# Cross-attention with a gated cell: the last 512 queries finished in two pieces of 256, with other banks, counts, instructions and engines

### What does this kernel compute?

```python
# x (1,1024,128), ctx_768 (1,6404,96)
q, k, v = norm(x) @ Wq, ctx @ Wk, ctx @ Wv               # 8 heads of 64
x = x + softmax(q k^T / 8) v @ Wo + bo
y = norm(x)                                              # layer norm over 128
f, i = sigmoid(y @ wf.T + c0 @ uf.T + bf), sigmoid(y @ wi.T + c0 @ ui.T + bi)
g = tanh(y @ wc.T + c0 @ uc.T + bc)
c = f * c0 + i * g
out = x + tanh(y @ wo.T + c @ uo.T + bo)
```

### What was edited?

Behind the last group, the second half is worked in two pieces of 256 queries, each with its own PSUM banks and semaphores, and the pieces are interleaved on every engine. The mean and variance of its layer norm come from VectorE's statistics instructions (two of each per piece), the power stays on GpSimd, and subtraction and scaling are one instruction for each tile. The three gate products of the first half stand between the last three products with V instead of behind them. The first half's cell is computed by GpSimd instead of VectorE. Its second-half counterpart fuses the multiplication by the state with the sum. The result of the second half is stored in two transfers.

```diff
...
+PART = QG // 2
...
+        heads_bank = [bank, scb[1]]
+        y_bank = [acc, bank]
+        rows_bank = [scb[2], scb[3]]
+        turned_bank = [scb[1], bank]
+        gates_bank = [[acc, scb[2], mxb[0], scb[1]], [scb[3], mxb[1], acc, bank]]
+        hrows_bank = [mxb[0], scb[2]]
...
-            for half in range(HALVES):
-                sp.wait_ge(res_done, half + 1)
-                sp.dma_start(out[0].rearrange("(n p) d -> p n d", p=P)[:, half * QT:(half + 1) * QT, :],
-                             res[half]).then_inc(stored, 16)
-            sp.wait_ge(stored, 16 * HALVES)
+            rows = out[0].rearrange("(n p) d -> p n d", p=P)
+            sp.wait_ge(res_done, 1)
+            sp.dma_start(rows[:, 0:QT, :], res[0]).then_inc(stored, 16)
+            for p in range(2):
+                sp.wait_ge(res_done, p + 2)
+                sp.dma_start(rows[:, QT + 2 * p:QT + 2 * p + 2, :],
+                             res[1][:, 2 * p:2 * p + 2, :]).then_inc(stored, 16)
+            sp.wait_ge(stored, 16 * 3)
...
-            inverse_root(QT, 2 * QT, x1_step, LN_STEPS + 2)
+            pool.wait_ge(gate_done, 1)
+            pool.tensor_scalar(fT[0], fT[0], cols[:, 5:6], None, ALU.mult).then_inc(cell_step, 1)
+            pool.wait_ge(gate_done, 3)
+            pool.tensor_tensor(iT[0], iT[0], gT[0], ALU.mult).then_inc(cell_step, 1)
+            pool.wait_ge(cell_step, 2)
+            pool.tensor_tensor(cT[0], fT[0], iT[0], ALU.add).then_inc(cell_step, 1)
+            for p in range(2):
+                pool.wait_ge(last_x1[p], 6)
+                root = row_mean[:, 2 * p:2 * p + 2, 1]
+                pool.tensor_tensor(root, root, stat[:, 3, 0:2], ALU.pow).then_inc(last_x1[p], 1)
...
-            p_times_v(N_STEPS - 2)
-            p_times_v(N_STEPS - 1)
+            def last_heads(p):
+                pe.wait_ge(last_div, 2 + p)
+                pe.transpose(heads_bank[p][:, 0:P], o_norm[:, 2 * p:2 * p + 2, :].rearrange("p a d -> p (a d)"),
+                             ident[:, :]).then_inc(last_turned, 1)
...
+            def last_gate_products(p, w):
+                b, q = gates_bank[p][w][:, 0:PART], queries_in(p)
+                pe.matmul(b, gateT_hi[:, w, :], xn2_hi[1][:, q], start=True, stop=False)
+                pe.matmul(b, gateT_lo[:, w, :], xn2_hi[1][:, q], start=False, stop=False)
+                return pe.matmul(b, gateT_hi[:, w, :], xn2_lo[1][:, q], start=False, stop=w < 3)
...
             pe.wait_ge(xn2_kept, 2)
-            pe.wait_ge(x1_step, 1)
             gate(0, 0, mxb[0])
             gate(0, 1, mxb[1])
+            p_times_v(N_STEPS - 2)
+            pe.wait_ge(p_ready, N_STEPS - 1)
+            gate(0, 2, scb[0])
+            p_times_v(N_STEPS - 1)
             pe.wait_ge(p_ready, N_STEPS)
-            gate(0, 2, scb[0])
-            turn_heads(GROUPS_OF_QUERIES - 1)
-            out_product(GROUPS_OF_QUERIES - 1)
-            output_rows(1, scb[1])
-
-            def gate_o_state(half, b):
-
-                pe.wait_ge(cell_step, 3 * (half + 1))
-                pe.matmul(b, uoT[:, :], cT[half], start=False, stop=True).then_inc(o_ready, 1)
-
-            def hidden_rows(half, b):
-                pe.wait_ge(h_done, half + 1)
-                for k in range(QT):
-                    m = pe.transpose(b[:, k * P:(k + 1) * P], hT[half][:, k * P:(k + 1) * P], ident[:, :])
-                m.then_inc(h_rows, 1)
-
+            pe.wait_ge(bank_free, USE["Y", GROUPS_OF_QUERIES - 2] + 1)
+            last_heads(0)
+            last_heads(1)
+            pe.wait_ge(gate_done, 2)
+            times_normalised(0, 3, mxb[1], False)
+            last_output(0)
+            last_output(1)
+            last_output_rows(0)
+            last_output_rows(1)
+            pe.wait_ge(cell_step, 3)
+            pe.matmul(mxb[1], uoT[:, :], cT[0], start=False, stop=True).then_inc(o_ready, 1)
+            last_normalised_turned(0)
+            last_normalised_turned(1)
+            for p in range(2):
+                pe.wait_ge(last_xlo, p + 1)
+                if p == 1:
+                    pe.wait_ge(h_done, 1)
+                    pe.wait_ge(last_gated, 1)
+                for w in range(3):
+                    last_gate_products(p, w).then_inc(last_gate, 1)
+                last_gate_products(p, 3)
             pe.wait_ge(gate_done, 3)
-            times_normalised(0, 3, mxb[1], False)
-            normalised_turned(1, scb[2])
-            gate_o_state(0, mxb[1])
-            pe.wait_ge(xn2_kept, 4)
-            pe.wait_ge(fin_step, 2 * GROUPS_OF_QUERIES)
-            gate(1, 0, acc[:, :])
-            gate(1, 1, spare_bank)
-            gate(1, 2, mxb[0])
-            times_normalised(1, 3, scb[1], False)
-            hidden_rows(0, scb[0])
-            gate_o_state(1, scb[1])
-            hidden_rows(1, scb[2])
+            for k in range(QT):
+                m = pe.transpose(scb[0][:, k * P:(k + 1) * P], hT[0][:, k * P:(k + 1) * P], ident[:, :])
+            m.then_inc(h_rows, 1)
+            last_gate_o_state(0)
+            last_gate_o_state(1)
+            last_hidden_rows(0)
+            last_hidden_rows(1)
...
             act.wait_ge(gate_step, 2)
-            heads_high(GROUPS_OF_QUERIES - 1)
             gate(0, 0, mxb[0])
             gate(0, 1, mxb[1][:, :])
+            last_heads_high(0)
+            last_heads_high(1)
             gate(0, 2, scb[0])
+            hidden(0, mxb[1][:, :])
             act.wait_ge(pv_done, N_STEPS)
-            normalised(1, scb[2])
-            hidden(0, mxb[1][:, :])
-            gate(1, 0, acc[:, :])
-            gate(1, 1, spare_bank)
-            gate(1, 2, mxb[0])
-            hidden(1, scb[1])
+            last_normalised(0)
+            last_normalised(1)
+            last_gates(0)
+            last_gates(1)
+            last_hidden(0)
+            last_hidden(1)
...
-            def cell(half):
-
-                dve.wait_ge(gate_done, 3 * half + 1)
-                dve.tensor_scalar(fT[half], fT[half], cols[:, 5:6], None, ALU.mult).then_inc(cell_step, 1)
-                dve.wait_ge(gate_done, 3 * half + 3)
-                dve.tensor_tensor(iT[half], iT[half], gT[half], ALU.mult).then_inc(cell_step, 1)
-                dve.wait_ge(cell_step, 3 * half + 2)
-                dve.tensor_tensor(cT[half], fT[half], iT[half], ALU.add).then_inc(cell_step, 1)
...
+            def last_divide():
+                dve.wait_ge(pv_done, N_STEPS)
+                dve.reciprocal(rden[:, :], acc4[:, :, DH]).then_inc(last_div, 1)
+                dve.wait_ge(last_div, 1)
+                for p in range(2):
+                    two = slice(2 * p, 2 * p + 2)
+                    dve.tensor_tensor(o_norm[:, two, :], acc4[:, two, 0:DH],
+                                      rden[:, two].rearrange("p (n a) -> p n a", a=1).broadcast_to([P, 2, DH]),
+                                      ALU.mult).then_inc(last_div, 1)
...
+            def last_residual(p):
+
+                dve.wait_ge(last_rows, p + 1)
+                n = slice(QT + 2 * p, QT + 2 * p + 2)
+                dve.tensor_tensor(x1[:, n, :], rows_bank[p][:, 0:PART].rearrange("p (n d) -> p n d", d=DM),
+                                  x_late[:, n, :], ALU.add).then_inc(last_x1[p], 1)
+                dve.wait_ge(last_x1[p], 1)
+                for k in tiles_in(p):
+                    dve.bn_stats(row_stats[:, k - QT, :], x1[:, k, :]).then_inc(last_x1[p], 1)
+                dve.wait_ge(last_x1[p], 3)
+                for k in tiles_in(p):
+                    dve.bn_aggr(row_mean[:, k - QT, :], row_stats[:, k - QT, :]).then_inc(last_x1[p], 1)
+                dve.wait_ge(last_x1[p], 5)
+                root = row_mean[:, 2 * p:2 * p + 2, 1]
+                dve.tensor_scalar(root, root, EPS, None, ALU.add).then_inc(last_x1[p], 1)
+
+            def last_norm(p):
+                dve.wait_ge(last_x1[p], 7)
+                for k in tiles_in(p):
+                    dve.tensor_scalar(xc[:, k, :], x1[:, k, :], row_mean[:, k - QT, 0:1], row_mean[:, k - QT, 1:2],
+                                      ALU.subtract, ALU.mult).then_inc(last_x1[p], 1)
...
+            def last_cells(p):
+                q = queries_in(p)
+                dve.wait_ge(last_gated, 3 * p + 3)
+                dve.tensor_tensor(iT[1][:, q], iT[1][:, q], gT[1][:, q], ALU.mult).then_inc(last_cell, 1)
+                dve.wait_ge(last_cell, 2 * p + 1)
+                dve.scalar_tensor_tensor(cT[1][:, q], fT[1][:, q], cols[:, 5:6], iT[1][:, q], ALU.mult,
+                                         ALU.add).then_inc(last_cell, 1)
...
-            divide(GROUPS_OF_QUERIES - 1)
-            heads_low(GROUPS_OF_QUERIES - 1)
-            add_output(GROUPS_OF_QUERIES - 1)
-            residual(1, scb[1])
-            layer_norm(x1, xc, sq2[1], QT, 2 * QT, x1_step, LN_STEPS + 2)
-            cell(0)
-            residual_end(1)
-            normalised_low(1, scb[2])
-            cell(1)
+            last_divide()
+            last_heads_low(0)
```

(128 more changed lines are left out.)

### Where does the old version spend its time?

How to read it: one execution, slowest core, us unless ns; L and a number is a source line. 1 busy time by engine, 2 the same in 40 slices (tenths; PEclk the granted TensorE clock), 3 DMA queues, 4 the chain that set the end, 5 groups by cost and what they waited for, 6 DMA issues and landing times.

```text
span 922.1 us, 31410 instructions
## 1 busy us (share of the span) xinstructions
PE 881.2 (96%) x14381; PEld 535.1 (58%) x14413; DVE 602.6 (65%) x635; ACT 706.9 (77%) x797; POOL 825.6 (90%) x466
## 2 busy tenths in 40 slices
PE   6998999999999999999999999999999999999974
PEld 4334666666566665666566665666566566666551
DVE  4976667676766667676776666676767667673414
ACT  5987878787787878787877877787877878777753
POOL 6698998999899989999999999999899998999980
PEclk8999999999999999999999999999999999999997
DMA  8000000000000000000000000000000000000000
GB/s 208 1 1 2 2 2 2 3 2 2 2 2 2 2 2 2 2 3 2 2 2 2 2 3 2 2 2 2 2 2 2 2 3 5 22 2 2 2 2 23
DMA packets 8012, 7.86 MB, mean 9 GB/s; under 512 B 1416, under 2 KB 6792, under 8 KB 7880
## 3 DMA queue, kind: packets, MB, share of 16 engines
q1 hardware_dynamic: 7448, 4.67, 2.1%
q10 hardware_dynamic: 432, 1.18, 0.4%
HBM read 5.33 MB, written 0.52 MB: 6 GB/s over the span
## 4 chain that ended last, share of the span: by engine, by line
PE 70%; POOL 19%; DVE 7%; ACT 3%; issue 1%; DMA 1%; DVEq 0%; ACTq 0%; POOLq 0%
PE sc L670 21%; POOL prob_lo L441 17%; PE accs L704 10%; PE mx L519 9%; PE accs L706 8%; PE accs L709 8%; DVE part_max L1142 4%; PE sc L690 4%; PE accs L503 2%; POOL V L394 1%; PE accs L505 1%; PE accs L507 1%; ACT prob L962 1%; DVE o_norm L1244 1%; PE accs L743 1%
## 5 line engine op out<-in xcount | busy, mean ns | idle before, releaser
L441 POOL TENSOR_TENSOR prob_lo<-prob 128x1024 bf16<-128x1024 f32 (+1 forms) x416 | 763.2, 1865 | 54.4 <-ACT prob L962 52.1
L1142 DVE TENSOR_REDUCE part_max<-mx 128x1 f32<-128x1024 f32 x368 | 450.1, 1223 | 223.6 <-PE mx L519 223.2
L962 ACT ACTIVATE prob<-sc 128x1024 f32<-128x1024 f32 (+1 forms) x416 | 396.9, 1006 | 139.2 <-PE sc L690 139.1
L704 PE MATMUL accs<-V,prob 128*128 128x65 bf16 x3264 | 306.2, 193 | 10.6 <-POOL prob_lo L441 8.4
L706 PE MATMUL accs<-V,prob 128*128 128x64 bf16 x3264 | 304.2, 194 | 0.0
L704 PEld LDWEIGHTS accs<-V,prob 128*128 128x128 bf16 x3264 | 228.1, 98 | 65.8 <-issue 33.5
L670 PE MATMUL sc<-q_hi,K 64*128 64x512 bf16 (+1 forms) x1664 | 245.3, 373 | 0.0
L706 PEld LDWEIGHTS accs<-V,prob 128*128 128x128 bf16 x3264 | 232.2, 97 | 0.0
L709 PE MATMUL accs<-V,prob_lo 128*128 128x65 bf16 x3264 | 231.2, 193 | 0.0
L980 ACT CAST sc<-shift 128x1024 f32<-128x1024 bf16 x192 | 188.4, 981 | 6.1
L670 PE MATMUL sc<-q_lo,K 64*128 64x512 bf16 (+1 forms) x832 | 156.7, 373 | 0.0
(11 more groups left out here) (211 smaller groups left out, 497.6 us busy)
## 6 DMA issues: line engine op xcount, KB each, us to landing
V<-in_ctx_dram ACTq DMA_DIRECT2D x3, 384.0 KB, 6.6
V<-in_ctx_dram SPq DMA_DIRECT2D x3, 384.0 KB, 8.5
V<-in_x_dram SPq DMA_DIRECT2D x2, 256.0 KB, 7.5
K<-in_L_xattn_Wo_dram SPq DMA_DIRECT2D x2, 256.0 KB, 9.7
ctx_lo<-in_x_dram SPq DMA_DIRECT2D x1, 512.0 KB, 4.4
V<-in_L_xattn_Wq_dram SPq DMA_DIRECT2D x1, 256.0 KB, 7.8
out_dram<-xnT_lo SPq DMA_DIRECT2D x1, 256.0 KB, 2.3
out_dram<-V SPq DMA_DIRECT2D x1, 256.0 KB, 2.3
```

The source lines that it names most:

```text
L441: pool.tensor_tensor(prob_lo[:, s, :], prob[:, s, :], prob_hi[:, s, :], ALU.subtract).then_inc(lo_pool, 1)
L704: pe.matmul(acc4[:, qt, :], hi, V[:, off:off + DH + 1], start=t == 0 and qt == 0, stop=False, skip_group_check=True)
L962: act.activation(p, sc[step % 2][:, :, 0:score_columns(step)], ACT.Exp, scale=SCALE).then_inc(p_ready, 1)
L1142: return dve.tensor_reduce(part_max[:, qts[0], piece:piece + 1], b[:, :, :], AX.XY, ALU.max)
```

### How fast was the old version?

| | before |
|---|---|
| time, median of 3 (lowest to highest) | 924.51 us (920.71 to 924.87) |
| the profiled execution: its own time | 923.93 us |
| the profiled execution: span | 922.1 us |
| mean granted TensorE clock | 0.989 of full speed |
| busy TensorE / GpSimd / ScalarE / VectorE | 96% / 90% / 77% / 65% of the span |
| last bf16 low part of the probabilities ends (GpSimd) | 895.54 us |
| last product with V ends, by the chain of waits | 896.13 us |
| last result on VectorE ends | 919.42 us |

### What was expected?

The tail was taken as bound by operations handed from engine to engine, no engine full. Terms -0.75 -1.05 -1.3 -2.4 -0.6 -1.35 sum to -7.45 us, less 0.3 for the clock: 917.4 us, range 914.5 to 920.6.

### Faster or slower?

The kernel now needs 0.7% less time.

| | before | after |
|---|---|---|
| time, median (lowest to highest) of 7 runs each | 923.57 us (920.71 to 927.34) | 917.77 us (916.79 to 919.00) |
| ratio after / before, 95% interval | | 0.993 (0.9915 to 0.9945) |
| the profiled execution: own time, span | 923.93, 922.1 us | 918.74, 916.9 us |
| mean granted TensorE clock | 0.989 | 0.987 |
| last low part on GpSimd ends | 895.54 us | 896.96 us |

A forecast was written before the change was run, and what follows sets the result against it.

The forecast's parts named there:

- the gates: Second half's gate products in the tail: left at 3.3 us, no change forecast.
- the turning: Turning and splitting until the first gate product (908.50 to 911.40): 2.85 us become 0.45, piece one passing under piece two.
- the output gate: Tail from the output gate to the result: 3.3 us become 1.95.
- the cell: Second half's cell in the tail: 1.45 us become 0.85.
- two smaller terms: Last low part to the turned heads, forecast -0.75 us, and heads to rows of the output, forecast -1.05 us.
- the layer norm: Residual and layer norm (902.18 to 908.50): 6.3 us become 5.0 up to the second piece; each piece pays a 1.17 us power.
- the last store: Store at the end of the tail: keeps its 2.7 us.
- 1.94 less 0.6 and 0.55: 1.94 us of gate products leave the heads' path; last product with V 0.6 us later, 0.55 us of division open.
- heads to rows: From turned heads to rows of the output (898.07 to 902.18): 4.1 us become 3.05.
- The gates moved ahead: First half's gate products move into TensorE's waits for GpSimd before the last product with V: net -0.75 us.
- The clock: Products at a lower clock after longer idle stretches of TensorE: 0.3 us taken off the gain.
- The way to a slower kernel: First half's GpSimd cell ahead of powers and turning: at 4 us per instruction, end 5 us later; slower's chance 0.03.

The follow-up runs named there:

- the pieces alone: Changed kernel keeping the two pieces, but first gates behind the products with V, first half's cell on VectorE, former layer norm: 922.57 us, ratio 0.9972.

### Why the prediction held, and which of its terms did not

The forecast was 917.4 us, with 914.5 to 920.6 as the range; the kernel took 917.77 against 923.57 us (ratio 0.993, 0.9915 to 0.9945). The forecast is 924.51 us, the median of the first three executions before, less 7.15 us. Over seven executions each the gain is 5.8 us, so that the time came out within 0.4 us is in part luck: the median before was 0.94 us lower than the base of the forecast. In the traces the tail, from the end of GpSimd's last low part of the probabilities to the end of the span, fell by 6.6 us, from 26.56 to 19.94. That too is a sum of misses of both signs: the gates, the turning, the output gate, the cell and two smaller terms came out 1.5 us worse than forecast in sum, the layer norm and the last store 0.9 us better. Two of the forecast's own figures are slightly off: 1.94 less 0.6 and 0.55 is 0.79, not 0.75, and from 908.50 to 911.40 it is 2.90, not 2.85.

**The main cause.** The gain is the overlap of two pieces of 256 queries in a tail where no engine is full. With the tail in one piece, and all other parts of the change kept, the kernel took 924.41 us, no different from before (0.9990, 0.9978 to 1.0002), and the tail 25.2 us, 5.2 more. Of these, 1.8 us lie in turning and splitting the normalised rows, 1.2 from the heads to the rows of the output, 1.1 from the output gate to the result, 0.5 in the cell and 0.5 in the last store, and none in the layer norm or the gates. But the pieces need the rest. Alone they shortened the tail by 2.3 us, the rest without them by 1.4, both together by 6.6, so 2.9 us come only from the combination. The chains of waits suggest how: statistics instructions, early gates and a cell off VectorE clear VectorE's string and the head of the queues, which both pieces share. Which of the three the pieces need most was tested only by undoing each singly (3.2, 3.4 and 0.6 us of tail), not in pairs.

**What bounds the tail: right.** The prediction read it as a string of operations handed from engine to engine, in which a piece gains only where two engines overlap. Turning and splitting up to the first gate product fell from 2.90 to 0.84 us (forecast -2.4, measured -2.06), heads to rows by 1.01 (forecast 1.05), output gate to result by 1.13 (forecast 1.35), the cell by 0.47 (forecast 0.6).

**The gates moved ahead: right as a term, too small as a condition.** The first half's three gate products went from behind the last product with V to places ahead of it. The forecast was -0.75 us, with the last product with V 0.6 us later; it ended 0.6 us later (1.20 instead of 0.59 us behind the last low part), and the term was -0.67. But with those gates put back behind it (and the output gate's products behind the rows of the output), the tail grew by 3.4 us, since ScalarE's table load of 1.28 us, the gates and GpSimd's cell then stand ahead of the turned pieces.

**The layer norm: gain undersized.** 6.3 us were to become 5.0 and became 4.5. The power was taken at 1.17 us, its time over four columns; over two it took 0.72. With the former layer norm (sum, mean, centring, square, sum, scaling) in both pieces instead of the statistics instructions the tail was 3.2 us longer.

**The clock: the term that was mis-sized.** The prediction left the gates at 3.3 us and took 0.3 us for "products at a lower clock after the longer idle stretches of TensorE". The gates took 4.22 us. TensorE was busy 0.64 of the 2 us from 902 to 904; the granted clock was 0.70 there and 0.50 from 904 to 908, the lower of its two levels (1.2 of 2.4 GHz), and the first 11 of the 24 products took about 0.21 us instead of 0.11. With TensorE's waits filled by products that nobody reads, the clock stayed at 1.00, the gates took 2.92 us and the tail was 1.5 us shorter. The fall itself is not new: before the change the clock was 0.50 too, from 902 on. But the gates started at 911.40 us then, and the clock came back between 912.0 and 912.4 (0.73 in that stretch); in the changed kernel they started at 907.28, and it came back between 909.4 and 909.8 (0.70). So 0.6 to 1.0 us of the gates lay in the lower clock before, and 2.1 to 2.5 us now.

The split in pieces is not what made the gates slower, as in one piece of 512 the gates took 4.23 us too. What goes with it is where TensorE makes the first half's product with the state. Before the change, and in the pieces alone, that product ended right at the first gate product, and the gates took 3.26 and 3.4 us; in the changed kernel it ended at 905.79 us, 1.5 us ahead, and in the four others that have it there without filled waits the gates took 4.0 to 4.9. No run moved that product alone, so this cause is not shown.

The Trainium skill, "TensorE: Matmul & The Clock Gate", Part 1, section "What's actually happening", says that the default state is throttled and that activity releases the throttle; the filled run agrees with it, 1.00 against 0.50 in the gates.

**The store: not seen.** It was left at 2.7 us and took 2.24; the last transfer carries half the bytes (128 KB, 1.9 us to landing, where 256 KB took 2.3), and in one piece it took 2.72 again.

**The way to a slower kernel did not come about.** It was the first half's cell on GpSimd, ahead of the powers and of TensorE's turning, at 4 us an instruction; they took 1.57, 1.27 and 1.26. The chain of waits names them, and still the same cell on VectorE gave 917.83 us, no gain, and a tail 0.6 us longer. From VectorE's scaling of the first piece to its copy 0.89 us passed with the cell on GpSimd and 0.84 without, so waiting for the cell held the second half up by 0.05 us; another 0.3 us went into a short VectorE instruction that ran beside the last step of GpSimd's cell (0.49 us instead of 0.17).

### What carries over to other kernels?

A tail that is a string of dependent steps over all engines shortens when the work is cut in pieces, but here most of that gain came only once the engine that both pieces share (VectorE) had its string cut and nothing of older work stood at the head of a queue: the pieces alone brought 2.3 us, with the rest 6.6. So losses measured by undoing one part at a time do not add up: they come to 12.4 us here (3.4, 0.6, 3.2 and 5.2). A chain of waits names the later of two ways, not by how much; look at when the other input was ready before moving work off it. A forecast that hits may be a sum of misses; compare it term by term. And where TensorE waits in such a tail, read the granted clock of the stretch before pricing its products, or keep it busy with products that nobody reads.

### What did the runs show of the hardware?

**A short instruction of VectorE waits for GpSimd's work on two tiles.** The addition of a constant to two columns takes VectorE 0.17 us, but beside a sum of two tiles of 128x512 on GpSimd 0.49 us, and it ends 0.02 us after that sum. VectorE and then GpSimd in the kernel after (start us, us, engine, line):

```profile
903.18 0.49 DVE L1459 TENSOR_SCALAR row_mean<-row_mean 128x2 f32<-128x2 f32 x1
...
904.84 0.17 DVE L1459 TENSOR_SCALAR row_mean<-row_mean 128x2 f32<-128x2 f32 x1
```

```profile
902.39 1.26 POOL L490 TENSOR_TENSOR K<-K 128x512 f32<-128x512 f32 x1
```

With the former layer norm the same kind of instruction took 0.83 us (900.92 to 901.75, GpSimd's sum ended at 901.73), and with the cell on VectorE both took 0.17. The statistics instructions beside the same sum, 0.49 us for two, did not stretch. The Trainium skill, "SBUF — State Buffer", section "Who interferes with whom", says that a tensor_scalar of VectorE can enter a mode that needs a port pair shared with GpSimd, and that whoever issues first holds it for the whole instruction; the ends agree, 903.67 against 903.65 us. But not every instruction of GpSimd did this. With the first half's gates put back behind the last products with V, the same VectorE addition came once beside GpSimd's scaling of one tile and kept its 0.17 us, and once beside its product of two tiles and took 0.66:

```profile
903.86 0.17 DVE L1458 TENSOR_SCALAR row_mean<-row_mean 128x2 f32<-128x2 f32 x1
...
905.19 0.66 DVE L1458 TENSOR_SCALAR row_mean<-row_mean 128x2 f32<-128x2 f32 x1
```

GpSimd's scaling ran from 903.02 to 904.59 us there and its product from 904.56 to 905.82. So in these runs GpSimd's work on two tiles held VectorE's addition up, and its work on one tile did not; only one execution shows the latter. Nor did every tensor_scalar stretch: VectorE's scaling of 128x128 by two columns kept its 0.34 us beside GpSimd's power (905.09 to 905.81 in the kernel after).

**The same clock falls once more, ahead of the change.** In the last group TensorE waits for GpSimd. From 880 to 882 us it was busy 0.61 us before the change, and the clock stayed at 1.00; in the execution after it was busy 0.72 us, and the clock was 0.58 and 0.56 in the next two stretches of 2 us. The run with TensorE's waits filled was busy 0.71 us in the same stretch, ahead of all added products, and kept 1.00, so these busy times do not tell the two cases apart. Of the 1.4 us by which that execution reached its last low part later, 0.5 were there before the fall (the same power on GpSimd starts at 876.40 us before and 876.90 after, and from 10 to 15 us the clock was 0.95 and 0.69), and the other 0.9 came behind it. In the eight profiled executions the last low part ended at 895.1 to 895.5 us where the clock stayed at 1.00 from 882 to 886, and at 896.2 to 897.4 us where it fell. Four did the one and four the other, the kernel before among the first and the changed one among the second; both cases occur among the changed kernel and its edits, whose work is the same up to there. That is why tails, and not spans, are compared here. The columns are bounds us, length, busy us of TensorE, its weight loads, VectorE, ScalarE and GpSimd, clock, DMA share and GB/s, before and then after:

```profile
880.00:882.00 2.00, 0.61 (x21) 0.49 (x17) 0.00 (x0) 1.37 (x2) 2.00 (x2) 1.00 0.00 0
882.00:884.00 2.00, 2.00 (x32) 1.00 (x28) 0.00 (x0) 0.46 (x1) 2.00 (x2) 1.00 0.00 0
```

```profile
880.00:882.00 2.00, 0.72 (x24) 0.60 (x20) 0.31 (x1) 1.86 (x2) 2.00 (x1) 1.00 0.00 0
882.00:884.00 2.00, 1.89 (x28) 1.48 (x30) 0.00 (x0) 0.00 (x0) 2.00 (x3) 0.58 0.00 0
884.00:886.00 2.00, 2.00 (x13) 0.61 (x8) 0.00 (x0) 0.68 (x1) 1.76 (x1) 0.56 0.00 0
```
